# The opening of the first attention: order of loads, splits and normalisations, the selector rows, and GpSimd's row

## The chip, the cores and the metric

The kernel runs on one Trainium2 chip, on all 8 cores of it, with one program. Each core has its own copy of the inputs, in its own order of batches, and writes the rows of its own batch; no instruction waits for another core. The metric is the device time of the slowest core in microseconds.

## The reference

Eight batches of 256 tokens with 128 features go through four layers of cross-attention and a feed-forward part. The change touches the first attention alone:

```python
def _layernorm(x, axis=-1, eps=1e-05):
    m = jnp.mean(x, axis=axis, keepdims=True)
    v = jnp.var(x, axis=axis, keepdims=True)
    return (x - m) / jnp.sqrt(v + eps)

def _L0_xattn_ref(x, context, Wq, Wk, Wv, Wo, bo):      # H = 16 heads of 8
    q = (x @ Wq.T).reshape(b, s, H, hd).transpose(0, 2, 1, 3)
    k = (context @ Wk.T).reshape(b, s, H, hd).transpose(0, 2, 1, 3)
    v = (context @ Wv.T).reshape(b, s, H, hd).transpose(0, 2, 1, 3)
    att = jax.nn.softmax(jnp.einsum('bhqd,bhkd->bhqk', q, k) * scale, axis=-1)
    o = jnp.einsum('bhqk,bhkd->bhqd', att, v)
    return o.transpose(0, 2, 1, 3).reshape(b, s, c) @ Wo.T + bo

x = x + _L0_xattn_ref(_layernorm(x, axis=-1), ctx_1024, ...)
x = x + _L0_ffn_ref(_layernorm(x, axis=-1), ...)        # experts over all tokens
# then attention and feed-forward of layers 1 to 3
```

## The kernel before

Every core computes the first attention for all eight batches (`attention_all`, line 265), because the experts of the layer after it rank tokens over all of them. From then on a core works mostly on its own batch. The order of every engine's instructions is written out by hand; semaphores join the engines.

Scores need more than bfloat16 can hold, so q and k are split into three bfloat16 parts each (`split`: copy, subtract, copy, subtract, copy), the parts are written to DRAM (`write_parts`, six blocks for k and six for q by `K_BLOCKS` and `Q_BLOCKS`, each in three issues) and read back as stacks of 96 rows, one per head, in two halves (`load_stacks`). A head's scores are one bfloat16 product of such stacks. Rows 96 to 127 of the stack of k are selector rows (`own_rows`), by which the negated row maximum, itself in three parts, is added in the same product. Stacks live in two buffers, u = 0 and 1, in turn.

The work of a batch: LayerNorm of x (`Norm`: `take_stats` on VectorE, `take_root` on ScalarE, `take_inverse` and `scale`, then transposes on TensorE with `tensor` and the copy out of PSUM on ScalarE with `scalar`), q and k (`project_qk`), their split, sixteen score products for the maxima alone (`max_scores`, L456) reduced on VectorE (`head_max`, L741), the maxima split on GpSimd (`split_max`, L854 and L859), turned on TensorE (`turn_max`, L463) and copied into the stack of q on ScalarE (`take_max`, L643), then sixteen score products again (`scores`, L479), exponentials on ScalarE (L675), the weighing of values (`weigh`, L497), and the output projection. `step(b)` on each engine interleaves the sixteen heads of batch b with the maxima of batch b+1, four heads behind (`LAG`), and with odd pieces at given heads (`QK_AT`, `NORM_AT` and so on). GpSimd's row of step b is: second half of the maxima of b, values of b+1, split of q and k of b+2, normalisation of b+4 (`PREPARED` = 4), first half of the maxima of b+1, bias.

The opening, ahead of step 0, is a chain of its own. SyncE loads ctx of batches 0 and 1, wk, x of batches 0 and 1, wq, and the rest of x, then writes k of batch 0 and loads its stacks, then wv, wo, bo and the rest of ctx. TensorE makes k of batch 0 (L580), runs nine products that only keep it busy (`keep_warm`, L159), transposes xn of batch 0 (L254), makes q of batch 0 (L587), and, when VectorE has split it (L731 to L734), places it: q of batch 0 doesn't go through DRAM, but a product with a 0/1 table for each pair of heads and each part puts it where a stack has it (`place`, L431), and ScalarE copies it out (L707). VectorE splits k of batch 0, measures and normalises batches 0 and 1 (L197, L201, L226, L237), measures 2 and 3, splits q, measures 4 to 7, then reduces the maxima of twelve heads, with the normalisation of batches 2 and 3 behind the ninth and tenth. GpSimd makes the tables, clears the second buffer of the stacks of k (L846) and `nparts`, copies the selector rows into that buffer in two halves (L900), clears `vaug` (L903), and then splits batch 1. ScalarE spreads the selector rows into the first buffer (L665) and takes all square roots.

## Time and profile before

| what | us |
|---|---|
| median of three runs (lowest, highest) | 429.7 (427.6, 430.81) |
| the profiled execution, device time of its slowest core | 431.42 |
| its span, core 5, from first to last instruction | 429.7 |
| spans of the other cores | 423.2 to 426.3 |
| busy in the span of core 5: PE, ACT, DVE, POOL | 380.2, 267.9, 235.7, 158.8 |

Instructions are named by engine, line and tile: PE is TensorE, PEld its weight loads, DVE is VectorE, ACT ScalarE, POOL GpSimd, SP SyncE, and SPq SyncE's issues of DMAs. A timeline row has the start, the duration of the merged instructions, and in brackets the idle time before it with what ended it. The granted clock is TensorE's, as a share of full speed.

### The profile page before, as it was taken

The numbers are of one execution on the slowest core, as the hardware profiler recorded it, in microseconds if no ns is written. First come the engines' busy times: TensorE is split into PE (matmuls) and PEld (weight loads), VectorE is DVE, ScalarE is ACT, GpSimd is POOL, SyncE is SP. The second block draws the span as 40 slices with busy tenths as digits, with TensorE's granted clock in tenths as the row PEclk, the third lists the DMA queues.
The fourth block names the chain that finished last, engine by engine and source line by source line (L and its number), as shares of the span: only waits on it lengthen the run. The fifth ranks groups of instructions, "written<-read, shape, count | busy, mean of one in ns | idle before, by whom it ended". The sixth has DMA issues, their size and how long they took to land. (4 is left out here: it accounts for less than half of the span.)

```text
span 429.7 us, 8558 instructions; the slowest of 8 cores (423.2 to 429.7 us)
## 1 busy us (share of the span) xinstructions
PE 380.2 (88%) x3013; PEld 267.0 (62%) x3013; DVE 235.7 (55%) x750; ACT 267.9 (62%) x570; POOL 158.8 (37%) x349
## 2 busy tenths in 40 slices
PE   4498999999899989999898989997987888999996
PEld 1375665666555634687884645884753443689996
DVE  5876787886768815198565613256727652302233
ACT  5168878878768875786853765732660475899300
POOL 7455375375342214379863251721232020000000
PEclk9689999999989999999999999999999999999999
DMA  6523645645458101901105941005120000000000
GB/s 171 129 73 76 165 134 150 154 146 149 130 169 227 75 2 22 325 36 48 27 2 154 376 165 43 2 0 175 67 66 11 2 0 2 5 2 1 2 2 13
DMA packets 39793, 37.56 MB, mean 87 GB/s; under 512 B 3731, under 2 KB 36678, under 8 KB 38726
## 3 DMA queue, kind: packets, MB, share of 16 engines
q1 hardware_dynamic: 39750, 37.01, 29.0%
q8 instruction: 24, 0.39, 0.4%
q14 instruction: 19, 0.16, 0.1%
HBM read 29.78 MB, written 7.21 MB: 86 GB/s over the span
## 5 line engine op out<-in xcount | busy, mean ns | idle before, releaser
L741 DVE TENSOR_REDUCE a_nmax<-bank 128x2 f32<-128x512 f32 x128 | 82.7, 686 | 29.4 <-PE bank L456 29.0
L675 ACT ACTIVATE a_probs<-bank 128x512 f32<-128x512 f32 x128 | 70.3, 605 | 11.7 <-PE bank L479 10.7
L1706 PE MATMUL bank<-xnT,expert_weights 128*128 128x256 f32 x324 | 74.5, 383 | 0.8 <-ACT xnT L261 0.5
L1706 PEld LDWEIGHTS bank<-xnT,expert_weights 128*128 128x128 f32 x324 | 59.9, 190 | 12.7 <-ACT ctxT L1823 2.8
L1725 PE MATMUL bank<-expert_weights,f_hidden 128*128 128x128 f32 x452 | 52.6, 276 | 1.5 <-ACT f_scaled_out L1850 0.9
L1725 PEld LDWEIGHTS bank<-expert_weights,f_hidden 128*128 128x128 f32 x452 | 51.9, 192 | 2.4 <-POOL f_hidden L2029 1.1
L456 PE MATMUL bank<-ks,qs 96*128 96x256 bf16 x256 | 50.0, 277 | 3.5 <-DMA ks<-a_k_dram 2.4
L479 PE MATMUL bank<-qs,ks 128*128 128x256 bf16 x256 | 49.1, 276 | 3.1 <-ACT qs L643 3.0
L159 PE MATMUL bank<-identb 128*128 128x512 bf16 x158 | 42.0, 394 | 2.0 <-DVEq L115 1.1
L2029 POOL TENSOR_TENSOR f_hidden<-ctxT 128x256 f32<-128x256 f32 x49 | 35.6, 745 | 17.3 <-ACT ctxT L1823 15.4
L497 PE MATMUL bank<-a_probs,vaug 128*32 128x256 f32 x512 | 35.0, 392 | 4.9 <-ACT a_probs L675 4.9
L479 PEld LDWEIGHTS bank<-qs,ks 128*128 128x128 bf16 x256 | 20.1, 97 | 21.7 <-ACT a_probs L675 14.2
L1369 ACT ACTIVATE a_probs<-bank 128x512 f32<-128x512 f32 (+1 forms) x48 | 26.2, 564 | 11.6 <-PE bank L1250 7.7
L1982 DVE SCALAR_TENSOR_TENSOR x<-bank,f_W,x 128x128 f32<-128x128 f32 x56 | 17.1, 346 | 27.5 <-PE bank L1725 27.2
L1818 ACT ACTIVATE f_hidden<-bank,f_b 128x256 f32<-128x256 f32 x64 | 27.7, 476 | 5.7 <-PE bank L1706 5.6
L456 PEld LDWEIGHTS bank<-ks,qs 96*128 96x128 bf16 x256 | 23.7, 99 | 10.6 <-DMA ks<-a_k_dram 3.0
L1822 ACT ACTIVATE ctxT<-bank 128x256 f32<-128x256 f32 x49 | 19.2, 392 | 13.4 <-PE bank L1706 8.2
L159 PEld LDWEIGHTS bank<-identb 128*128 128x128 bf16 x158 | 15.1, 101 | 18.4 <-issue 3.6
L854 POOL TENSOR_SCALAR a_nparts<-a_nmax 128x16 bf16<-128x16 f32 x16 | 3.4, 213 | 59.7 <-DVE a_nmax L741 59.4
L1423 DVE TENSOR_REDUCE a_nmax<-bank 128x2 f32<-128x512 f32 x32 | 20.5, 689 | 8.2 <-PE bank L1215 4.7
L497 PEld LDWEIGHTS bank<-a_probs,vaug 128*32 128x32 f32 x512 | 13.7, 110 | 17.8 <-ACT a_probs L675 7.1
L643 ACT ACTIVATE qs<-bank 32x512 bf16<-32x512 bf16 x32 | 18.6, 585 | 7.1 <-PE bank L463 6.4
(337 smaller groups left out, 627.3 us busy)
## 6 DMA issues: line engine op xcount, KB each, us to landing
expert_weights<-in_f_weights SPq DMA_DIRECT2D x8, 1024.0 KB, 12.3
expert_weights<-in_f_weights SPq DMA_DIRECT2D x8, 792.0 KB, 6.5
ks<-a_k_dram SPq DMA_DIRECT2D x32, 96.0 KB, 3.8
expert_weights<-in_f_weights SPq DMA_DIRECT2D x4, 768.0 KB, 11.0
qs<-a_q_dram SPq DMA_DIRECT2D x14, 192.0 KB, 3.5
a_k_dram<-a_parts SPq DMA_DIRECT2D x8, 192.0 KB, 2.3
a_q_dram<-a_parts SPq DMA_DIRECT2D x7, 192.0 KB, 2.1
ks<-a_k_dram SPq DMA_DIRECT2D x6, 192.0 KB, 3.3
```

What stands on the lines that cost most here:

```text
L159: pe.matmul(chip.psum[bank][:, :], chip.identb[:, :], chip.identb[:, :].unsqueeze(1).to_broadcast([P, CHUNK // P, P]), start=True, stop=True)
L456: i = pe.matmul(bank[:, t * S:(t + 1) * S], q[:, t * P:(t + 1) * P], k, start=True, stop=True)
L479: i = pe.matmul(bank[:, t * S:(t + 1) * S], k[:, t * P:(t + 1) * P], q, start=True, stop=True)
L497: i = pe.matmul(c.psum[PVB][32 * j:32 * j + 32, columns], c.vaug[:, u, t, h, :], probs[:, h % (2 * QUARTER), t * S:(t + 1) * S], start=(t ...
L675: act.activation(probs[:, h % (2 * QUARTER), :], c.psum[SCB[(H * b + h) % len(SCB)]][:, :], ACT.Exp, scale=SCALE).then_inc(exp_done, 1)
L741: dve.tensor_reduce(nmax[:, h // 8, :, h % 8], c.psum[MAXB[h % 2]][:, :].rearrange("p (t k) -> p t k", t=2), AXX, ALU.max, negate=True).th ...
L1369: act.activation(probs[:, h % (2 * QUARTER), 0:n_exp], c.psum[SCB[h % 2]][:, 0:n_exp], ACT.Exp, scale=SCALE).then_inc(exp_done, 1)
L1423: i = dve.tensor_reduce(nmax[:, h // 8, :, h % 8], bank[:, :].rearrange("p (t k) -> p t k", t=2), AXX, ALU.max, negate=True)
L1706: ins = pe.matmul(bank[:, k * OWN_COLUMNS:(k + 1) * OWN_COLUMNS], w[:, e, b, :], c.xnT[:, 0:OWN_COLUMNS], start=True, stop=True)
L1725: ins = pe.matmul(c.psum[DOWN_BANKS[e % len(DOWN_BANKS)]][:, t * D:(t + 1) * D], hidden[:, (HB * e + i) % RING, t * P:(t + 1) * P], w[:, e ...
L1818: act.activation(hidden[:, n % RING, :], bank[:, 0:OWN_COLUMNS], ACTF, bias=b1[:, e, i:i + 1]).then_inc(up_taken, 1)
L2029: pool.tensor_tensor(hidden[:, n % RING, :], act_out[:, n % SLOTS, :], linear[:, n % SLOTS, :], ALU.mult).then_inc(hidden_done, 1)
```

## The change

- SyncE: ctx and x of batch 0 come as pieces of their own ahead of those of batch 1, wv comes with them. Parts of q and k are written to DRAM as each is made, q and k in turn, and no longer behind the whole split. The selector rows of the second buffer are copied from the first one by one DMA, ahead of the writes of batch 1.
- TensorE: six idle products and not nine at first, two more ahead of placing; placing goes part by part as VectorE makes them; batch 0's q and the values use other banks; the values of the first group are made behind head 5. The transposes of batches 2 and 3 leave the opening: batch 2's come at head 2 of step 0, batch 3's at head 12 of step 0, and each later one a step later than before (`PREPARED` = 3).
- ScalarE: the copy of batch 0's transposes stands ahead of the root of batch 1; the exponential's table is loaded right behind that root; the six roots of batches 2 to 7 are gone.
- VectorE: batch 1 is measured behind the normalisation of batch 0; only batches 2 and 3 are measured ahead of the maxima, behind the split of q; 4 to 7 are measured at head 7 of steps 0 to 3; `vaug` is cleared here.
- GpSimd: it waits for both first normalisations ahead of its clearing of the second buffer; it takes the powers (variance plus epsilon, to the power -0.5) of batches 2 and 3 and scales 2 ahead of the split of batch 1 and 3 behind the values; powers and scaling of batches 4 to 7 stand at the end of its row in steps 0 to 3.

The lines that matter, indentation reduced:

```diff
-STACK_BANKS, V_BANKS = SCB + (PVB,), (SCB[1], SCB[2], TAIL, PVB)
+STACK_BANKS, V_BANKS = SCB + (PVB,), (TAIL, SCB[1], SCB[2], PVB)
...
-V_AFTER = (7, 8, 9, 11)
+V_AFTER = (5, 8, 9, 11)
...
-FIRST_WARM = 9
-PREPARED = 4
+FIRST_WARM, SPLIT_WARM = 6, 2
+PREPARED, MEASURED, FIRST_NORM_AT, STATS_AT = 3, 4, 2, 7
...
-        if b == 0:
-            sp.wait_ge(k0_split, 1)
-        else:
-            sp.wait_ge(split_done, b)
-        sides = ((1, k_dram, K_BLOCKS), (0, q_dram, Q_BLOCKS))
-        for n, where, blocks in sides[:1] if b == 0 else sides:
-            for first, count, part, step in blocks:
-                if step:
-                    src = parts[:, part:part + count, n, :]
-                else:
-                    src = parts[:, part:part + 1, n, :].to_broadcast([P, count, S])
-                sp.dma_start(where[u, :, first:first + count, :], src).then_inc(split_out, 16)
+        def write(n, where, block):
+            first, count, part, step = block
+            if step:
+                src = parts[:, part:part + count, n, :]
+            else:
+                src = parts[:, part:part + 1, n, :].to_broadcast([P, count, S])
+            sp.dma_start(where[u, :, first:first + count, :], src).then_inc(split_out, 16)
...
+        for made in range(PARTS):
+            if b:
+                sp.wait_ge(split_done, PARTS * (b - 1) + made + 1)
+            else:
+                sp.wait_ge(k0_split, made + 1)
+            write(1, k_dram, K_BLOCKS[PARTS - 1 - made])
+            if b:
+                write(0, q_dram, Q_BLOCKS[made])
...
-    load_ctx(0)
+    sp.dma_start(c.ctxT[:, 0:S], dram["ctxT"][:, 0:S]).then_inc(ctx_first, 16)
...
-    load_x(0)
+    sp.dma_start(c.x[:, 0:OWN, :], xs[:, 0:OWN, :]).then_inc(x_first, 16)
...
+    sp.dma_start(c.x[:, OWN:tiles, :], xs[:, OWN:tiles, :]).then_inc(x_in[0], 16)
+    sp.dma_start(c.ctxT[:, S:CHUNK], dram["ctxT"][:, S:CHUNK]).then_inc(ctx_in[0], 16)
+    sp.dma_start(wv[:, :], dram[f"{tag}_wv"]).then_inc(wv_in, 16)
...
-    for name, tile in (("wv", wv), ("wo", wo)):
-        sp.dma_start(tile[:, :], dram[f"{tag}_{name}"]).then_inc(weights_in, 16)
+    sp.dma_start(wo[:, :], dram[f"{tag}_wo"]).then_inc(weights_in, 16)
...
+    sp.wait_ge(own_rows_spread, 2)
+    sp.dma_start(c.ks[EXTRA:P, 1, :, :], c.ks[EXTRA:P, 0, :, :]).then_inc(own_rows_in, 16)
...
-    def place(g):
...
-        for part in range(PARTS):
-            i = pe.matmul(c.psum[STACK_BANKS[g // 2]][0:EXTRA, (g % 2) * S:(g % 2 + 1) * S],
-                          c.place[:, g, part, :], first_parts[:, part, :], start=(part == 0), stop=(part == PARTS - 1))
-        if g % 2:
+    def place(g, part):
...
+        i = pe.matmul(c.psum[STACK_BANKS[g // 2]][0:EXTRA, (g % 2) * S:(g % 2 + 1) * S],
+                      c.place[:, g, part, :], first_parts[:, part, :], start=(part == 0 and g % 2 == 0),
+                      stop=(part == PARTS - 1 and g % 2 == 1))
+        if g % 2 and part == PARTS - 1:
...
-            pe.wait_ge(k0_split, 1)
+            pe.wait_ge(k0_split, PARTS)
...
-            pe.wait_ge(v_copied, h)
+            pe.wait_ge(v_copied, h + 1)
...
-            pe.wait_ge(norm.copied, PREPARED)
+            pe.wait_ge(stack_copied, 1)
...
-            pe.wait_ge(own_rows_in, 2)
+            pe.wait_ge(own_rows_in, 16)
...
+            if first and h == FIRST_NORM_AT:
...
+                pe.wait_ge(mT_read, 2)
+                for g in range(2, PREPARED):
+                    norm.tensor(pe, c.xn, g, AUX, norm.normed, g - 2)
...
-    pe.wait_ge(ctx_in[0], 16)
+    pe.wait_ge(ctx_first, 16)
...
-    pe.matmul(c.psum[SCB[0]][:, 0:S], wq[:, :], c.xnT[:, 0:S], start=True, stop=True).then_inc(q0_ready, 1)
+    pe.matmul(c.psum[PVB][:, 0:S], wq[:, :], c.xnT[:, 0:S], start=True, stop=True).then_inc(q0_ready, 1)
...
+    keep_warm(c, pe, MAXB[0], SPLIT_WARM)
...
-    pe.wait_ge(q0_split, 1)
-    for g in range(4):
-        place(g)
+    for part in range(PARTS):
+        pe.wait_ge(q0_split, part + 1)
+        for g in range(4):
+            place(g, part)
+    pe.wait_ge(ctx_in[0], 16)
...
-            place(h + 4)
-        if h == 6:
...
-            pe.wait_ge(weights_in, 16 * 3)
+            for part in range(PARTS):
+                place(h + 4, part)
...
+            if h == V_AFTER[0]:
+                pe.wait_ge(wv_in, 16)
...
-        if h == 10:
...
-            pe.wait_ge(stack_copied, 1)
-            for g in range(2, PREPARED):
-                norm.tensor(pe, c.xn, g, SCB[0], norm.normed, g - 2)
+    pe.wait_ge(weights_in, 16 * 2)
...
-        at_least(act, split_done, b - 1)
+        at_least(act, split_done, PARTS * (b - 1))
...
+            if first and h == FIRST_NORM_AT:
+                norm.scalar(act, 2, AUX, 0, PREPARED - 2)
...
-    for half in range(2):
-        spread_own_rows(half)
+    spread_own_rows(0)
...
+    norm.scalar(act, 0, MAXB[0])
...
-    norm.scalar(act, 0, MAXB[0])
...
+    act.activation(warm[:, :], own_rows[:, 0:1], ACT.Exp)
...
+    spread_own_rows(1)
...
-    for g in range(2, norm.groups):
-        norm.take_root(act, g, LN_EPS)
...
-    act.activation(warm[:, :], own_rows[:, 0:1], ACT.Exp)
-    for g in range(3):
+    take_values(0)
+    for g in range(1, 3):
...
-    norm.scalar(act, 2, SCB[0], 0, PREPARED - 2)
...
-        chain(dve.tensor_copy(dst[:, 0, :], src))
-        dve.tensor_tensor(dst[:, 1, :], src, dst[:, 0, :], ALU.subtract)
+        dve.tensor_copy(dst[:, 0, :], src).then_inc(done, 1)
+        dve.wait_ge(done, 1)
+        dve.tensor_tensor(dst[:, 1, :], src, dst[:, 0, :], ALU.subtract).then_inc(done, 1)
...
+        dve.wait_ge(done, 2)
...
+            if h == STATS_AT and b + MEASURED < B:
+                dve.wait_ge(x_in[(b + MEASURED) // 2], 16)
+                norm.take_stats(dve, b + MEASURED, c.x)
...
-        dve.wait_ge(x_in[0], 16)
+        dve.wait_ge(x_in[0] if b else x_first, 16)
...
-    for b in range(2):
...
-    for b in range(2, B):
-        if b == 4:
-            dve.wait_ge(q0_ready, 1)
-            split(c.psum[SCB[0]][:, 0:S], first_parts, q0_split)
+    dve.wait_ge(q0_ready, 1)
+    split(c.psum[PVB][:, 0:S], first_parts, q0_split)
+    for b in range(2, MEASURED):
...
+    dve.memset(c.vaug[:, :, :, :, :], 0.0).then_inc(values_cleared, 1)
+    dve.wait_ge(values_cleared, 1)
+    dve.memset(c.vaug[:, :, :, :, HD:HD + 1], 1.0).then_inc(values_cleared, 1)
...
-        if h in (8, 9):
-            norm.normalise(dve, h - 6, c.x, c.xn)
-    dve.wait_ge(norm.rooted, norm.groups)
-    later = slice(PREPARED * OWN, TILES)
-    dve.reciprocal(norm.rstd[:, later], norm.rstd[:, later]).then_inc(norm.inverted, 1)
...
+    pool.wait_ge(norm.normed, 2)
...
+    chain(pool.memset(power[:, :], -0.5))
...
-            pool.wait_ge(q0_split, 1)
-        split(qk[:, :, :], rest[:, :, :], [parts[:, n, :, :] for n in range(PARTS)], split_done)
+            pool.wait_ge(q0_split, PARTS)
+        src = qk[:, :, :]
+        for n in range(PARTS):
+            pool.tensor_scalar(parts[:, n, :, :], src, 1.0, 1.0, ALU.mult, ALU.mult).then_inc(split_done, 1)
+            if n < PARTS - 1:
+                pool.wait_ge(split_done, PARTS * (b - 1) + n + 1)
+                chain(pool.tensor_tensor(rest[:, :, :], src, parts[:, n, :, :], ALU.subtract))
+                src = rest[:, :, :]
...
-    def normalise(b):
...
-        pool.wait_ge(norm.inverted, PREPARED + 1)
-        norm.scale(pool, b, c.x, c.xn)
+    def take_power(b, n):
...
+        every = slice(OWN * b, OWN * (b + n))
+        pool.wait_ge(norm.spread, b + n)
+        chain(pool.tensor_scalar(spreads[:, every], norm.st[:, every, 1], LN_EPS, None, ALU.add))
+        chain(pool.tensor_tensor(norm.rstd[:, every], spreads[:, every], power[:, 0:1].to_broadcast([P, OWN * n]),
+                                 ALU.pow))
...
-    for half in range(2):
-        pool.tensor_scalar(c.ks[EXTRA:P, 1, 8 * half:8 * half + 8, :], own_rows[EXTRA:P, :].unsqueeze(2)
-                           .to_broadcast([MROWS, PAIRS, S]), 1.0, 1.0, ALU.mult, ALU.mult).then_inc(own_rows_in, 1)
-        pool.wait_ge(own_rows_in, half + 1)
-    pool.memset(c.vaug[:, :, :, :, :], 0.0).then_inc(values_cleared, 1)
-    pool.wait_ge(values_cleared, 1)
-    pool.memset(c.vaug[:, :, :, :, HD:HD + 1], 1.0).then_inc(values_cleared, 1)
+    take_power(2, MEASURED - 2)
+    for b in range(2, PREPARED):
+        norm.scale(pool, b, c.x, c.xn)
...
-    pool.wait_ge(weights_in, 16 * 3)
+    norm.scale(pool, PREPARED, c.x, c.xn)
...
+    pool.wait_ge(weights_in, 16 * 2)
...
-        if b + PREPARED < B:
-            normalise(b + PREPARED)
...
+        if b + MEASURED < B:
+            take_power(b + MEASURED, 1)
+            norm.scale(pool, b + MEASURED, c.x, c.xn)
```

## Rows read from the trace of the kernel before

**Rows 1.** Spans and granted clock of the cores.

```profile
core 1: 425.8 us, clock 0.992
...
core 5: 429.7 us, clock 0.984
```

**Rows 2.** Timeline (start, us, instruction, [idle before]): next stage begins, cores 1 and 5.

```profile
160.24 0.49 DVE L1874 BATCH_NORM_STATS2 f0n_parts<-x 128x6 f32<-128x128 f32 x2 [0.25 <-PEq L115]
...
164.79 0.49 DVE L1874 BATCH_NORM_STATS2 f0n_parts<-x 128x6 f32<-128x128 f32 x2 [0.25 <-PEq L115]
```

**Rows 3.** Windows, core 5, one step: us; PE, PEld, DVE, ACT, POOL busy; clock, DMA, GB/s.

```profile
49.60:65.60 16.00, 14.88 (x152) 10.05 (x152) 12.17 (x29) 13.14 (x27) 8.89 (x19) 1.00 0.52 144
```

**Rows 4.** Timeline of core 1, the opening.

```profile
6.97 0.48 DVE L197 BATCH_NORM_STATS2 a0n_parts<-x 128x6 f32<-128x128 f32 x2
...
7.76 0.30 ACT L209 ACTIVATE a0n_rstd<-a0n_st,eps 128x2 f32<-128x2 f32 x1 [1.34 <-DVE a0n_st L201]
...
8.47 0.64 DVE L237 TENSOR_SCALAR xn<-x,a0n_st,a0n_rstd 128x128 f32<-128x128 f32 x2
...
9.88 0.38 ACT L261 ACTIVATE xnT<-bank 128x256 f32<-128x256 f32 x1 [1.17 <-PE bank L254]
...
11.12 0.42 DVE L731 CAST a_first_parts<-bank 128x256 bf16<-128x256 f32 x1
...
11.19 1.78 SPq L395 DMA_DIRECT2D ks<-a_k_dram  x4
...
12.37 1.60 DVE L734 TENSOR_TENSOR a_first_parts<-a_rest,a_first_parts 128x256 bf16<-128x256 f32 x1
...
14.11 2.76 PE L431 MATMUL bank<-a_first_parts,place 128*96 128x256 bf16 x12 [2.81 <-DVE a_first_parts L734]
...
18.18 5.00 DVE L741 TENSOR_REDUCE a_nmax<-bank 128x2 f32<-128x512 f32 x8 [1.58 <-PE bank L456]
...
18.64 0.62 POOL L854 TENSOR_SCALAR a_parts<-a_qk 128x512 bf16<-128x512 f32 x1 [2.81 <-ACT a_qk L636]
...
23.16 3.34 SPq L379 DMA_DIRECT2D a_k_dram<-a_parts  x3
...
27.97 0.39 PE L479 MATMUL bank<-qs,ks 128*128 128x256 bf16 x2
```

**Rows 5.** Timeline of core 5, from its first scores.

```profile
33.42 0.39 PE L479 MATMUL bank<-qs,ks 128*128 128x256 bf16 x2
...
42.95 1.58 POOL L237 TENSOR_SCALAR xn<-x,a0n_st,a0n_rstd 128x128 f32<-128x128 f32 x2
...
43.48 2.77 DVE L741 TENSOR_REDUCE a_nmax<-bank 128x2 f32<-128x512 f32 x4 [0.69 <-PE bank L456]
...
52.74 0.21 POOL L854 TENSOR_SCALAR a_nparts<-a_nmax 128x16 bf16<-128x16 f32 x1 [5.52 <-DVE a_nmax L741]
...
118.89 0.39 PE L456 MATMUL bank<-ks,qs 96*128 96x256 bf16 x2 [2.02 <-DMA ks<-a_k_dram]
```

**Rows 6.** Timeline of core 5, the opening.

```profile
9.45 2.21 DVE L237 TENSOR_SCALAR xn<-x,a0n_st,a0n_rstd 128x128 f32<-128x128 f32 x2
...
9.68 3.87 POOL L900 TENSOR_SCALAR ks<-a_own_rows 32x2048 bf16<-32x2048 bf16 x2
...
11.76 3.74 DVE L237 TENSOR_SCALAR xn<-x,a0n_st,a0n_rstd 128x128 f32<-128x128 f32 x2
...
13.61 1.80 POOL L903 MEMSET vaug<- 128x2048 f32 x1
...
23.10 0.69 DVE L741 TENSOR_REDUCE a_nmax<-bank 128x2 f32<-128x512 f32 x1 [2.44 <-PE bank L456]
```

**Rows 7.** Windows of core 1, PE alone: us, busy, granted clock, DMA share, GB/s.

```profile
14.00:16.00 2.00, 1.89 (x9) 0.50 0.65 133
```

**Rows 8.** Timeline of core 1, wait for the second batch's stacks.

```profile
34.03 0.50 PE L456 MATMUL bank<-ks,qs 96*128 96x256 bf16 x2 [2.59 <-DMA ks<-a_k_dram]
```

**Rows 9.** DMA issues of the page: KB each, median us to landing.

```profile
ks<-a_k_dram SPq DMA_DIRECT2D x32, 96.0 KB, 3.8
```

9 lines of the change are left out of this document (6 added, 3 removed).

## Prediction

> **What bounds the kernel now.** I read the view of all cores first. The metric is the slowest core's time; in the profiled execution that is core 5 with a span of 429.7 us, while core 1 has 425.8 [rows 1]. The execution's own time is 431.42 us, 1.7 above the span, and the median of three runs is 429.7, so this execution lies 1.7 above the median. No instruction waits for another core. Next I asked where the first attention ends on each: the next stage starts at 164.79 on core 5 and at 160.24 on core 1 [rows 2]. From there to the end of the span both need the same, 264.9 and 265.6 us. So the whole spread between cores is made in the first attention, and what the change saves there arrives in the span unchanged.
>
> Inside it there are eight steps of 16.0 us. In one of them TensorE is busy 14.9, ScalarE 13.1, VectorE 12.2 and GpSimd 8.9 us [rows 3]: the steps are close to TensorE's own work, and the change takes none of that away. What it can shorten is the stretch before the first scores (27.97 on core 1, 33.42 on core 5 [rows 4, 5]) and the waits for stacks.
>
> Why do two cores with one program differ by 5.5 us there? On core 1 the pair of VectorE scalings of batch 0 takes 0.64 us [rows 4]. On core 5 the pair takes 2.21 and the pair of batch 1 3.74 [rows 6]. They run beside GpSimd's two copies of the selector rows (9.68 to 13.55) and its clearing of vaug (13.61 to 15.41), and the last scaling ends at 15.50, 0.09 after that clearing. Core 5 got its inputs about 1 us later and lost that race. Core 1 pays as well, once: the last operation of the split of q0 takes 1.60 us at 12.37, ending at 13.97 [rows 4], just after GpSimd's copies there. The Trainium skill (SBUF — State Buffer, "Who interferes with whom") says the same of a VectorE operation that uses both ports, or reads two SBUF inputs: it and a GpSimd instruction exclude each other for a whole instruction. By that rule the trace agrees. The rule also says that a memset on VectorE does not contend here, so by it the moved clearing costs its own length and blocks nobody.
>
> A second loss is TensorE's clock: on core 1 it is granted 0.50 (1.2 instead of 2.4 GHz) in 14 to 16 us [rows 7], after the engine had nothing for 2.81 us, so twelve placing products take 2.76 us [rows 4]. The third is a wait for the second batch's stacks, 2.59 us on core 1 at 34.03 [rows 8]; on core 5, late anyway, hardly any.
>
> **The change part by part (core 1's times, the uncontended chain).** Front loads: the same bytes in smaller pieces, two more issues, and wv ahead. A queue issue is about 0.45 us (four in 1.78 [rows 4]), so SyncE is 1.35 later, at about 5.6, still before the first part of k0 exists. I count nothing gained for the smaller first pieces (0 to 0.5).
>
> VectorE to the first split: statistics of batch 0 start at 6.97, the root runs 7.76 to 8.06 [rows 4]. Reciprocal, gaps and scaling are 0.25 + 0.64, so xn of batch 0 is ready at 8.95. Before, 9.11 (8.47 + 0.64) led to a copied transpose at 10.26 (9.88 + 0.38): 1.15, now 10.1. ScalarE takes batch 1's root only after that copy: 0.35, then 0.85 for reciprocal and scaling: 11.3. The q0 product is ready 0.86 after the copy (11.12 less 10.26 before), at 10.96, so VectorE is the later one. The split needs 1.7 us unblocked (11.12 to 12.37 plus 0.43): 13.0, against 13.97. The wait of GpSimd for both normalisations keeps its 1.8 us memset of keys out of this stretch; behind it on GpSimd are only nparts, the powers and batch 2's scaling, needed later.
>
> VectorE then measures batches 2 and 3 (0.79 each [rows 4]) and clears vaug, 1.80 as on GpSimd [rows 6] plus 0.3 for the ones: 13.0 + 1.6 + 2.1 = 16.7. Four statistics of batches 4 to 7 (3.2 us) leave the opening.
>
> TensorE: two parts are placed while the third is split; at full clock the last four products are 0.5, and k and q of batch 1 with the first score 1.3 (16.87 to 18.18 before): 14.8. At half clock it is about 16.5. The two warm products fill the hole that held core 1's clock down, so I take full clock; either way VectorE is later. Batch 0's stacks: SyncE began loading at 11.19, 4.2 us after the split of k0 had ended (statistics begin at 6.97), and the same x loads still stand ahead of its writes; I keep this start (up to 1.4 earlier). Half 0 is issued by 12.15 and lands 3.8 later, the median of all such loads [rows 9]: 16.0. The first maximum is therefore bound by VectorE at 16.7, against 18.18 on core 1. Core 5's inputs are 1 us later (9.45 against 8.47 for the first scaling), so 17.7 there against 23.10 [rows 6]: 5.4 saved.
>
> From the first maximum to the first scores core 1 takes 9.8 us (27.97 less 18.18). Transposing and copying batches 2 and 3, two VectorE normalisations and ScalarE's six roots leave it. I count 0.9 of it, the shortest piece of the chain that had to be waited for on TensorE; bounds 0 and 1.8. 8.9 remain: first scores at 25.6 on core 1 and 26.6 on core 5, against 33.42: 6.8 saved. GpSimd must fit under it: the power, an operation this trace does not show (nearest rows: 0.21 for 16 elements, 0.79 for 128, half of 1.58; I take 0.4 with its addition), a scaling of 1.58 [rows 5] and the split of batch 1, 4.5 us (18.64 to 23.16, where SyncE's writes start [rows 4]), end at about 21.1 (statistics at 14.6, then 0.4, 1.6 and 4.5), and the eighth maximum is at 21.7: covered, with 0.6 to spare. ScalarE's second spreading (1.9) ends at 13.8, before the first stack copy is due.
>
> Copying the selector rows by a DMA removes 3.87 us of GpSimd. It costs one issue and waits in SyncE's queue ahead of batch 1's writes, but both halves are spread by 13.8, before SyncE arrives. The rows are wanted only in step 1. Zero; if its cover went, 3 to 4 us.
>
> Batch 1's stacks: the split is written part by part, so after its last part only two issues remain of six: 1.0 instead of 3.0 us. Writes issued by 22.1, landed about 1.3 later, first half issued by 24.7, landed 3.8 later [rows 9]: 28.5. It is wanted 3.9 after the first scores, 29.5. I leave 0.3 us of wait. Bounds: 0, and 2.6 as on core 1 now.
>
> Steps. From first scores to the next stage core 5 takes 131.4, of which 2.4 are stack waits [rows 2, 5]: 128.9 clean. Added: transposes of batches 2 and 3 on TensorE inside steps, 0.8 (0 to 2, since batch 2's copy on ScalarE stands between step 0's exponentials and TensorE's next projection); statistics at head 7 of four steps, 0.79 each, into a VectorE gap of 0.69 [rows 5]: 0.1 each, 0.4 (0 to 3). GpSimd's normalisation moves to the end of its row, where it idles 5.52 us [rows 5]: zero. Sum 130.4 with the 0.3 above.
>
> Core 5: 26.6 + 130.4 = 157.0. It also had a random wait of 2.02 us for stacks at 118.89 [rows 5]; earlier writes give two microseconds of margin, but the weights' loads share the queue. I let the slowest of eight cores keep half of it: 158.0. That is 6.8 below 164.8: 431.4 less 6.8 is 424.6. Since the executions shown lie at 427.6 to 431.4 and part of the gain is that of an unlucky core, I say **424.5 us**, 1.2% under the median.
>
> **The rivals.** *A, the stacks keep the gain.* SyncE's three writes took 3.34 us on core 1, where three issues are 1.4 [rows 4], with nothing of its own to wait for. If such a stall stays, batch 1's stacks land at 30.4, TensorE waits 0.9 to 2.6 us and loses its clock for a while (0.7): 424.5 + 2.5 = 427.0. For it: core 1 waits 2.59 there now [rows 8]. Against it: the order was six issues behind one split.
>
> *B, the slowest core is made in the steps.* Only the gain of an ordinary core arrives, about 2.4 at the start (27.97 to 25.6), and a core with a full stall of 2 us and a clock dip (1 us) sets the time: 427.5.
>
> *C, better still.* Earlier parts end all stack waits in the steps and the moved transposes fall into holes: 424.5 less 1.0, 0.8, 0.4 and 0.3: 422.0.
>
> *D, slower than before: the power on GpSimd is slow.* Its place: ahead of batch 1's split in the opening, and at the end of four rows. With P us per power the opening loses P less 1.0 (0.4 counted, 0.6 to spare); each row loses what P plus 1.9 (scaling and gaps) exceeds 5.5. From P = 4.5 the gain of 6.9 is gone (3.5 and four times 0.9), at P = 6 the time is 424.5 + 5.0 + 9.6 = 439. For it: the trace has no such operation. Against it: its operation on 16 elements takes 0.21 us [rows 5]. The Trainium skill (GPSIMD Engine Reference, "Instruction dispatch") states about 6 us for the first call of a freshly loaded function; by that, paid once, the time would be near 429.5. No first use on GpSimd in these rows shows such a gap.
>
> **How the numbers follow.** Forecast 0.54, own range 421.5 to 427; A 0.16; B 0.13; C 0.11; D 0.05. The case of the page's first call gets 0.01, under no change. Faster by over 1% is under 425.4, slower over 434.0; 1% is about what a measurement of this kernel can tell from no change. Faster: three quarters of the forecast, C and a little of A: 0.41 + 0.11 + 0.03 = 0.55. Slower: D, 0.05. The same: 0.40. The range 420.5 to 428.8 takes in C, A, B and the bounds of the unknown costs but D.
>
> **What would show it.** Right: VectorE's scalings of batches 0 and 1 at 0.3 each on all cores, no 1.60 us operation in the split of q0; granted clock 1.00 from 12 to 18 us; first maximum at 16 to 18 on every core, waiting for VectorE and not for a stack; first scores at 25 to 27; powers under 1.2 us; next stage at 155 to 158.5, with the spread between cores halved. Wrong: a first score matmul released by a ks DMA (the stacks of batch 0 are then the bound), a wait for stacks of over 1 us in step 0, GpSimd's maxima split later than VectorE's eighth maximum, or steps longer than 16.2 us in the first four.

## The result, and the profile after

The changed kernel takes 424.05 us in the median (423.3 to 425.3), the kernel before 429.64 (427.6 to 430.8) beside it: a ratio of 0.9877, with a 95% interval of 0.984 to 0.991. I had said 424.5. Now and then an execution runs with the four cores of a die at a lower granted clock and some per cent longer; such executions are left out of all medians and ratios. The execution that was profiled took 425.31 us, 1.7 above its longest span, as before. The spans of the cores:

```profile
core 1: 420.0 us, clock 0.992
core 2: 417.9 us, clock 0.995
...
core 5: 420.1 us, clock 0.999
core 6: 423.6 us, clock 0.994
```

The slowest core is now core 6. The next stage starts on these four at 155.12, 152.93, 154.21 and 158.98. These are the timelines' rows for cores 1, 5 and 6; the first two answer to [rows 2]:

```profile
155.12 0.48 DVE L1902 BATCH_NORM_STATS2 f0n_parts<-x 128x6 f32<-128x128 f32 x2 [0.25 <-PEq L115]
...
154.21 0.48 DVE L1902 BATCH_NORM_STATS2 f0n_parts<-x 128x6 f32<-128x128 f32 x2 [0.25 <-PEq L115]
...
158.98 0.49 DVE L1902 BATCH_NORM_STATS2 f0n_parts<-x 128x6 f32<-128x128 f32 x2 [0.25 <-PEq L115]
```

From there to the end of the span core 6 needs 264.6 us and core 1 264.9, what the cores needed before [rows 2]: nothing behind the first attention changed. In the rest of this document a kernel is described by three means over its eight cores, from their timelines: the first maximum, the first scores, and the start of the next stage, with the latest core's beside it. A "stack wait" is TensorE's idle time, from the first scores on, that a DMA of ks ended.

| kernel | first maximum | first scores | next stage, mean | latest | step-0 stack waits |
|---|---|---|---|---|---|
| before | 20.21 | 30.07 | 160.79 | 164.79 | 0 to 2.6 |
| after | 16.76 | 25.94 | 155.43 | 158.98 | 0 to 3.1 |

The mean gain is 5.4 us, and 4.1 of it is there at the first scores; the stack waits of all steps are 0.4 shorter in the mean (1.66 against 2.11), and what is left of the steps is 0.8 shorter. The opening of core 1, beside [rows 4]:

```profile
6.45 0.48 DVE L197 BATCH_NORM_STATS2 a0n_parts<-x 128x6 f32<-128x128 f32 x2
...
7.78 0.60 DVE L237 TENSOR_SCALAR xn<-x,a0n_st,a0n_rstd 128x128 f32<-128x128 f32 x2
...
9.71 0.60 DVE L237 TENSOR_SCALAR xn<-x,a0n_st,a0n_rstd 128x128 f32<-128x128 f32 x2
...
11.47 0.43 DVE L752 TENSOR_TENSOR a_first_parts<-a_rest,a_first_parts 128x256 bf16<-128x256 f32 x1
...
11.70 2.39 PE L441 MATMUL bank<-a_first_parts,place 128*96 128x256 bf16 x12
...
12.81 1.78 SPq L401 DMA_DIRECT2D ks<-a_k_dram  x4
...
13.39 0.23 POOL L919 TENSOR_SCALAR a_spreads<-a0n_st 128x4 f32<-128x4 f32 x1 [0.37 <-DVE a0n_st L201]
13.60 1.76 DVE L828 MEMSET vaug<- 128x2048 f32 x1 [0.38 <-issue]
13.70 1.04 POOL L920 TENSOR_TENSOR a0n_rstd<-a_spreads,a_power 128x4 f32<-128x4 f32 x1
...
15.69 0.38 PE L467 MATMUL bank<-ks,qs 96*128 96x256 bf16 x2 [0.73 <-DMA ks<-a_k_dram]
...
16.10 3.74 DVE L759 TENSOR_REDUCE a_nmax<-bank 128x2 f32<-128x512 f32 x6 [0.49 <-PE bank L467]
...
17.00 0.62 SPq L421 DMA_DIRECT2D ks<-ks  x1
...
22.65 1.16 PE L457 MATMUL bank<-a_wv,ctxT 128*128 128x128 f32 x8 [1.25 <-DMA ctxT<-in_ctxT]
...
27.84 0.38 PE L490 MATMUL bank<-qs,ks 128*128 128x256 bf16 x2
```

Its clock behind the wait for ctxT:

```profile
24.00:26.00 2.00, 2.00 (x12) 0.50 0.90 263
```

What to see: both pairs of scalings are 0.60 long and the last operation of the split 0.43, where it was 1.60; placing begins at 11.70 instead of 14.11. Then part of the gain is lost. VectorE has cleared vaug by 15.6 and idles 0.49 us ahead of the maximum at 16.10, because TensorE's first matmul with ks waits 0.73 us for a DMA. At 22.65 TensorE waits again, 1.25 us, for ctxT, whose loads were issued from 15.59 on, and from 24 to 27 us its clock stands at 0.50. So 11.7 us lie between first maximum and first scores, where the undisturbed cores have 8.7: the first scores are at 27.84, hardly before the 27.97 of [rows 4]. Core 5, with [rows 5, 6] as its counterpart, has no such wait before its first scores:

```profile
8.39 0.60 DVE L237 TENSOR_SCALAR xn<-x,a0n_st,a0n_rstd 128x128 f32<-128x128 f32 x2
...
10.58 0.60 DVE L237 TENSOR_SCALAR xn<-x,a0n_st,a0n_rstd 128x128 f32<-128x128 f32 x2
...
11.87 1.78 SPq L401 DMA_DIRECT2D ks<-a_k_dram  x4
...
16.08 2.80 SPq L421 DMA_DIRECT2D ks<-ks  x1
...
16.79 0.63 DVE L759 TENSOR_REDUCE a_nmax<-bank 128x2 f32<-128x512 f32 x1
...
31.01 0.39 PE L467 MATMUL bank<-ks,qs 96*128 96x256 bf16 x2 [1.13 <-DMA ks<-a_k_dram]
```

Its scalings take 0.60 each, where they took 2.21 and 3.74, its first maximum is at 16.79 instead of 23.10, and its first scores at 25.71 instead of 33.42. The last row is its wait for batch 1's stacks, 1.13 us. The view of windows on core 1, granted clock third from the end, answers to [rows 7]:

```profile
12.00:14.00 2.00, 2.00 (x13) 0.61 0.10 29
14.00:16.00 2.00, 1.27 (x8) 1.00 0.78 163
```

In 12 to 14 us the clock is 0.61 here, 0.50 on cores 0, 2 and 7, and 1.00 on the other four; from 16 to 22 us it is 1.00 on all eight. Core 4's row is odd: the clock is given as 1.00, but its twelve placing products take the 2.77 us that they take on cores 0 and 2 at 0.50. A step of 16 us on core 2, as in [rows 3]:

```profile
48.00:64.00 16.00, 14.99 (x157) 10.37 (x155) 13.13 (x34) 13.43 (x27) 10.18 (x22) 1.00 0.52 150
```

GpSimd is busy 1.3 us more of it (8.89 in [rows 3]) and VectorE 1.0 us; TensorE the same within about 0.1. Last, the wait that sets the slowest core. Core 6, and its clock in the same stretch:

```profile
17.23 0.38 PE L467 MATMUL bank<-ks,qs 96*128 96x256 bf16 x2 [2.58 <-DMA ks<-a_k_dram]
...
33.08 0.57 PE L467 MATMUL bank<-ks,qs 96*128 96x256 bf16 x2 [2.56 <-DMA ks<-a_k_dram]
```

```profile
30.00:32.00 2.00, 0.52 (x4) 1.00 0.89 221
32.00:34.00 2.00, 0.93 (x5) 0.79 0.60 162
34.00:36.00 2.00, 2.00 (x19) 0.50 0.58 173
36.00:38.00 2.00, 1.57 (x14) 0.86 0.44 131
```

It waits 2.58 us for batch 0's stacks and 2.56 for batch 1's, and behind the second its clock stands at 0.50 for some 3 us. Taking the stack waits out of the time from first scores to next stage leaves 127.3 or 127.4 us on cores 1, 2, 4, 5 and 7, whose longest wait was 1.47, and 128.3, 128.5 and 129.1 on cores 0, 3 and 6, with 3.12, 1.91 and 2.56. In this profile the three longest waits thus cost 1.0 to 1.8 us beside themselves. Length alone does not decide it: behind core 1's 1.25 us above the clock fell, while in another profile of the same kernel (a8 below) core 6 waited 2.11 us, kept 1.00 and needed 127.3 us for its steps. What decides it is not shown. The median time to landing of the half-size ks loads is 3.9 us on the page, as the 3.8 of [rows 9].

### The profile page after: what moved, and what is told of

It reads as the page before. It is cut to its first block and busy times, and to the rows that moved or that the text cites. A ratio compares the mean times of both kernels' runs of the same rounds, so it can differ in the third digit from the quotient of the medians.

```text
span 423.6 us, 8563 instructions; the slowest of 8 cores (417.9 to 423.6 us)
## 1 busy us (share of the span) xinstructions
PE 376.6 (89%) x3012; PEld 265.7 (63%) x3012; DVE 231.4 (55%) x745; ACT 266.6 (63%) x565; POOL 162.1 (38%) x360
## 5 line engine op out<-in xcount | busy, mean ns | idle before, releaser
L467 PEld LDWEIGHTS bank<-ks,qs 96*128 96x128 bf16 x256 | 23.8, 98 | 13.3 <-issue 4.5
L2010 DVE SCALAR_TENSOR_TENSOR x<-bank,f_W,x 128x128 f32<-128x128 f32 x56 | 17.0, 346 | 27.5 <-PE bank L1753 27.3
```

The lines of the kernel that those rows point to most:

```text
L467: i = pe.matmul(bank[:, t * S:(t + 1) * S], q[:, t * P:(t + 1) * P], k, start=True, stop=True)
```

## The experiments

All ratios are against the kernel before on the same chip (434.02, 436.32, 431.39 and 430.67 us in the four sets), with 95% intervals in brackets.

| run | time | ratio | first max. | first scores | next stage | latest |
|---|---|---|---|---|---|---|
| set 1: rows later (a1) | 426.87 | 0.981 [0.976, 0.986] | 16.94 | 26.26 | 154.32 | 156.65 |
| x later (a2) | 425.46 | 0.978 [0.973, 0.983] | 16.03 | 24.67 | 153.07 | 154.94 |
| both (a3) | 426.10 | 0.980 [0.974, 0.987] | 16.10 | 24.74 | 152.97 | 155.07 |
| copies wait (b1) | 432.07 | 0.995 [0.992, 0.998] | 19.65 | 29.57 | 159.18 | 160.21 |
| set 2: changed kernel (a8) | 432.20 | 0.990 [0.984, 0.996] | 16.89 | 26.05 | 155.09 | 159.60 |
| whole writes (a4) | 433.25 | 0.992 [0.989, 0.996] | 16.72 | 26.22 | 157.67 | 162.08 |
| row middle (a7) | 433.70 | 0.993 [0.991, 0.996] | 16.68 | 26.11 | 157.93 | 161.06 |
| GpSimd copies (a9) | 431.27 | 0.988 [0.984, 0.992] | 16.62 | 29.33 | 156.80 | 157.16 |
| set 3: changed kernel (c3) | 425.45 | 0.986 [0.983, 0.988] | 17.14 | 26.88 | 156.57 | 158.16 |
| both (c2) | 422.33 | 0.979 [0.976, 0.981] | 16.25 | 24.89 | 153.08 | 157.66 |
| clearing on GpSimd (a5) | 424.68 | 0.985 [0.982, 0.988] | 17.12 | 27.07 | 156.28 | 160.53 |
| set 4: rows in the gap (d1) | 422.93 | 0.980 [0.976, 0.984] | 16.36 | 24.99 | 153.41 | 158.64 |

Times are medians in us. The stage times are those of one profiled execution each, and the "latest" column is made by whichever core had an unlucky transfer in it; the means and the waits carry the readings. The changed kernel was profiled three times, and its mean start of the next stage was 155.43, 155.09 and 156.57: two profiles can differ by 1.5 us with no change in the kernel.

**Is the queue what holds the stacks? (a1, a2, a3)** The changed kernel's SyncE issues the selector rows' DMA ahead of batch 1's writes, and three x loads ahead of batch 0's. The view of DMA issues of core 0 between 16 and 22 us, the core with the slowest writes, shows how long what is queued there takes (KB each, us from issue to landing):

```profile
ctxT<-in_ctxT SPq DMA_DIRECT2D x2, 256.0 KB, 8.1
ks<-ks SPq DMA_DIRECT2D x1, 256.0 KB, 8.6
a_q_dram<-a_parts SPq DMA_DIRECT2D x1, 192.0 KB, 7.2
a_k_dram<-a_parts SPq DMA_DIRECT2D x1, 192.0 KB, 5.2
```

a1 moves the selector rows behind batch 1's loads:

```diff
-            sp.wait_ge(own_rows_spread, 2)
-            sp.dma_start(c.ks[EXTRA:P, 1, :, :], c.ks[EXTRA:P, 0, :, :]).then_inc(own_rows_in, 16)
             write_parts(1)
             load_stacks(1)
+            sp.wait_ge(own_rows_spread, 2)
+            sp.dma_start(c.ks[EXTRA:P, 1, :, :], c.ks[EXTRA:P, 0, :, :]).then_inc(own_rows_in, 16)
```

> The changed kernel with the DMA of the selector rows behind the loads of batch 1's stacks. In the changed kernel that DMA took 8.6 us and batch 1's writes, queued behind it, 5 to 7 us in place of about 2, so the stacks came late on seven cores (waits of 0.7 to 3.1 us in step 0). Theory 'the copy in front': it alone held the writes up. Then the writes land in 2 to 3 us, the loads of the stacks start by 24 (25.0 to 27.6 now), the wait in step 0 is under 0.5 us on every core, and the mean start of the next stage falls from 155.4 to about 153.5. Rival 'bytes in front': the 0.77 MB of context and the x loads ahead of them were it; then the writes still take 4 us or more and the next stage starts within 0.5 us of 155.4. Time: 422.5 by the first, 424 by the second.

a2 leaves one chunk of x in front and loads the other two behind batch 1's stacks:

```diff
-            for g in range(1, CHUNKS):
-                load_x(g)
+            load_x(1)
...
             load_stacks(1)
+            load_x(2)
+            load_x(3)
```

> The changed kernel with the loads of x of batches 4 to 7 (0.5 MB) taken from the front and put behind the loads of batch 1's stacks; they are first needed at head 7 of step 0. 'Bytes in front': the stacks of batch 0 begin loading near 9.5 in place of 11.8 to 13.0, the first maximum no longer waits for a ks DMA (0.3 to 2.6 us now on six cores) but for VectorE, at about 15.8 to 16.3 on every core, the context comes earlier, and batch 1's writes land in 3 us. The next stage starts 1.5 us earlier in the mean (154). 'The copy in front': the first maximum comes earlier all the same, but the writes of batch 1 still take 5 to 7 us and the wait in step 0 stays at 1 to 3 us or grows; next stage 155. If VectorE at head 7 waits for x there, that shows as a wait for an x DMA in step 0.

a3 does both, with the selector rows between the two chunks.

> Both moves at once: x of batches 4 to 7 and the selector rows' DMA behind the loads of batch 1's stacks. If each has its own share, the next stage starts at 152.5 in the mean and the time is 421.5; if one of the two holds all of it, this is as the better of the two alone. A rival cost: step 1 waits for the selector rows or head 7 of step 0 for x, each then seen as a wait for that DMA.

On core 0 of a1 the same writes land in a third to a half of the time:

```profile
ctxT<-in_ctxT SPq DMA_DIRECT2D x1, 256.0 KB, 4.7
a_q_dram<-a_parts SPq DMA_DIRECT2D x1, 192.0 KB, 3.0
a_k_dram<-a_parts SPq DMA_DIRECT2D x1, 192.0 KB, 2.0
```

Batch 1's loads then begin at 23.97 instead of 27.63, and the stack waits of step 0 are 0.22, 0, 0.41, 0, 0, 0.16, 2.24 and 0.31 us on cores 0 to 7, where they were 3.12, 0, 1.47, 1.91, 1.44, 1.13, 2.56 and 0.69. Not every core is so clean: on core 5 the writes still took 3.3 to 4.9 us, beside ctxT loads of about 8. And on core 1 the opening was worse, ahead of anything that a1 changes: SyncE needed 5.37 us to issue k0's three writes, TensorE waited 5.24 us for batch 0's stacks, and the first maximum came at 19.30. In a2, with the selector rows in front again, it is batch 0 that gains; core 0's queue:

```profile
4.16 0.43 SPq L357 DMA_DIRECT2D x<-in_x  x1
5.49 1.62 SPq L376 DMA_DIRECT2D a_k_dram<-a_parts  x3
10.14 1.79 SPq L401 DMA_DIRECT2D ks<-a_k_dram  x4
```

The loads of batch 0's stacks begin at 9.4 to 10.4 us on the eight cores instead of 11.8 to 13.0, no first maximum waits for a stack any more, and the first scores come 1.3 us earlier. But batch 1's writes took 2.8 to 5.2 us on core 0, and step-0 waits of up to 2.19 remain. a3 has both effects, with single waits of 2.13, 1.23 and 1.12 left. Over all eight cores:

| kernel | batch 1's writes, mean to landing | step-0 stack waits, mean |
|---|---|---|
| changed kernel, three profiles | 4.70, 4.56, 4.57 | 1.54, 1.37, 1.58 |
| rows later (a1) | 3.62 | 0.42 |
| x later (a2) | 2.73 | 0.90 |
| both (a3), and once more (c2) | 2.14, 2.04 | 0.60, 0.54 |

So both theories were right in part. Taking x away helps the writes more than taking the selector rows away, in part because everything behind it, the selector rows' DMA too, is then issued some 2.5 us earlier; the waits shrink more with a1 all the same, as its first scores come 1.6 us later than those of a2. The next stage starts 1.1 us earlier in the mean with a1, and 2.4 with a2 and with a3, than in the changed kernel's first profile. The 2.4 is clear of all three profiles of the changed kernel; the 1.1 is not, and by stage and time a3 is not told apart from a2. Whether the writes wait for their turn in the queue, or share the DMA engines with what was issued ahead of them, these runs do not separate.

**Rows copied by GpSimd (a9, beside a8).** a8 is the changed kernel on this chip. a9 is the same with the DMA copy taken out and GpSimd copying ahead of the powers:

```diff
-            sp.wait_ge(own_rows_spread, 2)
-            sp.dma_start(c.ks[EXTRA:P, 1, :, :], c.ks[EXTRA:P, 0, :, :]).then_inc(own_rows_in, 16)
...
-                    pe.wait_ge(own_rows_in, 16)
+                    pe.wait_ge(own_rows_in, 2)
...
+            for half in range(2):
+                pool.tensor_scalar(c.ks[EXTRA:P, 1, 8 * half:8 * half + 8, :], own_rows[EXTRA:P, :].unsqueeze(2)
+                                   .to_broadcast([MROWS, PAIRS, S]), 1.0, 1.0, ALU.mult, ALU.mult).then_inc(own_rows_in, 1)
+                pool.wait_ge(own_rows_in, half + 1)
             take_power(2, MEASURED - 2)
```

> The changed kernel itself once more, as the base of this set of runs on one chip. Ratio to the kernel before 0.975 to 0.99; mean first maximum at 16.8, first scores at 25.9, next stage at 155.4 with waits for stacks of 0.7 to 3.1 us in step 0.

> The changed kernel with the selector rows of the second buffer copied by GpSimd again (two of 1.9 us, behind its clearings and ahead of the powers), and no DMA for it. 'Copy by DMA pays': batch 1's split ends 3.9 us later, at about 25.5, the first scores move from 25.9 to 28 to 29, and one operation of q0's split or the statistics may meet the copies; next stage 156.5 to 158. Rival 'the DMA costs as much as it saves': its 8.6 us hold batch 1's writes up, so without it the writes land in 2 us and the loads of the stacks start near the same 26 to 27 as now; next stage within 1 us of 155.4.

The copies delay the first scores by 3.3 us (29.33 against 26.05), but stack waits are gone on six cores (0.19 and 0.81 on the others), and batch 1's writes, issued later, land in 2.1 us in the mean. So the next stage is only 1.7 later in the mean, and the eight cores start it between 156.4 and 157.2. The time does not tell the two kernels apart (431.27 against 432.20, intervals overlapping). In this pair of profiles the copy by DMA bought 1.7 us in the mean core, beside c3's 156.57 only 0.2, and nothing that the metric, a slowest core, shows.

**Writing part by part (a4).** Every write waits until all three parts are split:

```diff
-                        sp.wait_ge(split_done, PARTS * (b - 1) + made + 1)
+                        sp.wait_ge(split_done, PARTS * b)
...
-                        sp.wait_ge(k0_split, made + 1)
+                        sp.wait_ge(k0_split, PARTS)
```

> The changed kernel, but a batch's parts are written only when all three are made (the same six DMAs, every one waiting for the whole split). Theory 'earlier issues pay': batch 1's stacks start loading up to 2 us later than in the changed kernel, the wait in step 0 grows by 1 to 2 us on every core, later steps see waits of 0.2 to 1 us, next stage 1.5 to 2 us later. Rival 'the queue sets it': behind the selector rows' DMA the writes land when that is through, whenever they were issued, so the loads start at the same time and the next stage stays within 0.5 us.

First maximum and first scores stay; step-0 stack waits grow to 0.61 to 4.03 us (mean of all stack waits 2.99 against 1.36 in a8), and the next stage is 2.6 us later in the mean (1.1 beside c3's profile). The loads of batch 1's stacks begin only 0.5 us later than in a8 (27.3 against 26.8 in the mean of the cores), since the later writes land faster, in 2.7 us against 4.6. Core 5:

```profile
35.04 0.61 PE L467 MATMUL bank<-ks,qs 96*128 96x256 bf16 x2 [4.03 <-DMA ks<-a_k_dram]
```

The whole time moves by 1.0 us, less than it can tell apart here.

**GpSimd's row (a7).** The powers and the normalisation of batch b + 4 stand behind the split of q and k instead of at the row's end:

```diff
                 if b + 2 < B:
                     split_qk(b + 2)
+                if b + MEASURED < B:
+                    take_power(b + MEASURED, 1)
+                    norm.scale(pool, b + MEASURED, c.x, c.xn)
                 if b + 1 < B:
                     split_max(b + 1, 0)
                 add_bias(b)
-                if b + MEASURED < B:
-                    take_power(b + MEASURED, 1)
-                    norm.scale(pool, b + MEASURED, c.x, c.xn)
```

> The changed kernel with the powers and normalisations of batches 4 to 7 in the middle of GpSimd's row, between the split of q and k and the first half of the next batch's maxima, where the normalisation stood before. They cost 0.23 + 0.73 + 1.58 us and gaps, 2.7 in all. If the place matters, the maxima's split of steps 0 to 3 is late by up to 2.5 us, TensorE waits for the turned maximum, and the next stage comes 2 to 8 us later. Rival 'covered anyway': GpSimd had 0.3 us of idle there with the 1.6 us normalisation in place, and TensorE turned the result 0.8 us later, so at 1.1 us more work only 0.5 us a step shows, 2 us in all or less.

Stack waits out, the steps take 130.6 us in the mean against 127.7 in a8. What the order does shows in the waits of core 7 between 28 and 100 us, first in this kernel, then in the changed one (us in total, times, longest):

```profile
ACT qs L658 <- PE bank L474: 5.5, 4, 1.6
...
PE bank L474 <- POOL a_nparts L875: 2.1, 3, 0.7
```

```profile
ACT qs L658 <- PE bank L474: 2.9, 4, 0.7
```

The maxima's split is 2.8 us later (0.23, 0.73 and 1.58 us and the gaps between them stand ahead of it), TensorE waits for it before it spreads the maxima, and ScalarE for that. The whole time, 433.70 against 432.20, is later by less than the intervals leave open; the reading rests on the steps of the eight cores.

**The shared port by itself (b1).** The kernel before, with one wait that keeps GpSimd's selector-row copies behind VectorE's two normalisations:

```diff
+        pool.wait_ge(norm.normed, 2)
         for half in range(2):
             pool.tensor_scalar(c.ks[EXTRA:P, 1, 8 * half:8 * half + 8, :], own_rows[EXTRA:P, :].unsqueeze(2)
```

> The kernel before with one wait more: GpSimd's copies of the selector rows wait for both first normalisations of VectorE, as the changed kernel's clearing does. 'Port' theory: VectorE's four scalings take 0.3 us each on all eight cores, the 2.2 and 3.7 us pairs of cores 5 and 7 are gone, but the last operation of q0's split now meets the copies and takes 1 to 2 us on all cores. The first maximum comes at 19 to 20 on every core, and the slowest core loses its 4 us lag: 427 in place of 429.7. Rival 'late inputs': cores that get their inputs late stay late by all of it, the first maximum still spreads from 18 to 23, time 429.7.

```profile
8.47 0.64 DVE L237 TENSOR_SCALAR xn<-x,a0n_st,a0n_rstd 128x128 f32<-128x128 f32 x2
...
12.27 1.84 DVE L734 TENSOR_TENSOR a_first_parts<-a_rest,a_first_parts 128x256 bf16<-128x256 f32 x1
```

These are rows of core 5. In the kernel before every core was hit once or twice: the pair of batch 1 took 1.99 to 3.99 us on seven cores, on cores 5 and 7 that of batch 0 took 2.21 and 2.19 as well, and core 1 had its 1.60 in the split. Here the long scalings are gone on every core (0.60 to 0.89 a pair), and the block moves to the last operation of the split of q0, 1.65 to 1.84 us on all eight, where seven cores had 0.43 and core 1 had 1.60. The cores' ends draw together, 160.21 at the latest instead of 164.79, and the time falls by 0.5% [0.2, 0.8]. In the profiles one wait gives 1.6 us in the mean core and 4.6 in the latest; the median time, 432.07 against 434.02, has 2.0 of it. The latest core's 4.6 is in part chance: core 5 of the kernel before also had a wait of 2.02 in its steps [rows 5].

**Where vaug is cleared (a5, beside c3).** GpSimd clears it ahead of the powers, VectorE not at all.

```diff
-            dve.memset(c.vaug[:, :, :, :, :], 0.0).then_inc(values_cleared, 1)
...
+            pool.memset(c.vaug[:, :, :, :, :], 0.0).then_inc(values_cleared, 1)
...
             take_power(2, MEASURED - 2)
```

> The changed kernel with vaug cleared by GpSimd again, behind its other clearings and ahead of the powers, and nothing in its place on VectorE. 'VectorE was the limit': the first maximum comes up to 1 us earlier where the stacks are there (16.0 at best), but batch 1's split ends 2 us later (23.5) and the first scores move from 26.0 to about 27.5; next stage 1 us later. Rival 'the stacks are the limit anyway': the first maximum stays at 16.8, as it waits for batch 0's stacks, and only GpSimd's delay shows, 1.5 to 2 us.

> The changed kernel as the base of this set: ratio to the kernel before 0.985 to 0.992, next stage at 155.2 in the mean, slowest core at 157 to 160.

424.68 against 425.45, the first maximum at 17.12 against 17.14: no difference. VectorE is 1.9 us freer, and on six cores the first matmul with ks waits 0.34 to 2.60 us for the stacks instead. Of the 1.5 to 2 us by which both theories had GpSimd's clearing delay the first scores, 0.2 show beside c3 (27.07 against 26.88) and 1.0 beside a8 (26.05).

**Is the best version better, and what is left? (c2, d1)** c2 is a3 once more, on the chip of c3.

> Once more the version with x of batches 4 to 7 and the selector rows' DMA behind the loads of batch 1's stacks, with more rounds and beside the changed kernel on one chip. By the first look next stage at 153.0 in the mean against 155.2: 0.4 to 0.8% under the changed kernel. Rival: the difference between the chips of the first two sets made it look better, and here both have the same ratio to the kernel before.

422.33 against 425.45; 0.9786 [0.976, 0.981] against 0.9856 [0.983, 0.988]: the intervals do not overlap, and the two moves in SyncE's queue together are worth 0.7%. By set 1, x alone may well be worth as much. Single waits stay in it too, one of 2.68 us on core 5, which makes the 157.66. In d1 x is late as in a2, and the selector rows are copied by GpSimd, in its idle time behind batch 3's normalisation:

```diff
             take_v(0, 0)
             norm.scale(pool, PREPARED, c.x, c.xn)
+            pool.wait_ge(norm.normed, PREPARED + 1)
+            for half in range(2):
+                pool.tensor_scalar(c.ks[EXTRA:P, 1, 8 * half:8 * half + 8, :], own_rows[EXTRA:P, :].unsqueeze(2)
...
```

The wait makes GpSimd finish its own scaling before it copies.

> The changed kernel with x of batches 4 to 7 loaded behind batch 1's stacks, and the selector rows copied by GpSimd behind its scaling of batch 3, in the 3.8 us that it idles at the start of step 0 (from about 26 us): neither a DMA nor work ahead of the split of batch 1. If the two causes found so far are all there is, first maximum 16.1, first scores 24.8, waits in step 0 under 0.5 us on most cores, next stage at 152.5 in the mean, ratio to the kernel before 0.976 to 0.979. Rival 'the place isn't free': the copies end near 30, GpSimd's split of step 0's maxima is late and the split of batch 2 with it, step 0 or 1 grows by 0.5 to 1.5 us, and the ratio is 0.980 to 0.984, no better than with the DMA moved back (0.979).

It is as fast as c2 in its ratio, 0.980, and the place is free: on the six cores with waits of at most 0.5 us the steps take 127.2 to 127.4 us. Seven cores start the next stage at 151.3 to 154.1; core 0 does at 158.64:

```profile
31.66 0.61 PE L466 MATMUL bank<-ks,qs 96*128 96x256 bf16 x2 [3.14 <-DMA ks<-a_k_dram]
```

```profile
26.51 0.97 SPq L401 DMA_DIRECT2D ks<-a_k_dram  x2
...
28.00 2.65 SPq L401 DMA_DIRECT2D ks<-a_k_dram  x2
```

Neither the selector rows nor the late x stood in front of these stacks, and the writes were issued in 0.33 to 0.49 us each; still the second pair of loads needed 2.65 us to be issued, where the first needed 0.97, and TensorE waited 3.14 us. This remainder (single cores, other ones in each run) is not explained: whether other cores' traffic or this core's own ctxT loads hold it was not tried.

## Why the prediction came out, and where its steps did not

**What held.** The race between GpSimd's copies and VectorE was the source of the slow cores [rows 4, 6]: b1 shows it alone, and the change ends it on every core. The Trainium skill (SBUF — State Buffer, "Who interferes with whom") states this lock for VectorE operations that use both ports, and for those with two SBUF inputs beside a GpSimd instruction that reads SBUF. The trace agrees with both kinds, the scaling (0.60 alone, 2.21 and 3.74 on core 5 before, beside the copies and the clearing behind them) and the subtraction that ends the split (0.42, and 1.84 beside the copies of b1). It agrees for the memset too: VectorE clears vaug in 1.76 us on core 1, and the power (1.04) and scaling (1.58, as in [rows 5]) that GpSimd runs beside it lose nothing. What is saved in the first attention arrives whole in the span. The first scores came at 25.94 in the mean (25.6 and 26.6 predicted), 8.6 to 8.9 us behind the first maximum on six cores (8.9 predicted), and the latest next stage at 158.98 (158.0). The spread between cores I wanted halved; it went only from 6.6 us (158.18 to 164.79) to 6.1 (152.93 to 158.98), since waits for the stacks, on other cores in each run, took the place of the race.

**"The first maximum is bound by VectorE at 16.7."** The time was near (16.76 in the mean; 16.10 on core 1, for which the 16.7 was worked out, and 16.79 on core 5, which was to have 17.7), the cause not. VectorE's own chain was done at 15.6 on core 1, 1.1 us before the forecast, and on six of eight cores the first matmul with ks waited 0.28 to 2.58 us for the stacks; on five of them VectorE idled for it. a5, which takes the clearing of vaug from VectorE, leaves the first maximum where it was (17.12 against 17.14). The failing step is "I keep this start" for SyncE's loads at 11.19. They began at 11.8 to 13.0, 1.5 us later in the mean than before (10.7 to 11.3). Core 1 before, then after:

```profile
2.72 1.53 SPq L355 DMA_DIRECT2D x<-in_x  x3
7.08 1.44 SPq L379 DMA_DIRECT2D a_k_dram<-a_parts  x3
```

```profile
4.13 1.77 SPq L357 DMA_DIRECT2D x<-in_x  x3
5.95 1.49 SPq L376 DMA_DIRECT2D a_k_dram<-a_parts  x3
```

The writes of k0 are issued 1.1 us earlier, but the three x chunks ahead of them 1.4 later, behind the smaller first pieces and wv, and the writes take 4.0 to 5.8 us to land where they took 2.3 to 3.1. The prediction had this delay, "SyncE is 1.35 later", and priced it at nothing. That the chunks hold the stacks up, a2 shows: it takes two out, and the loads begin at 9.4 to 10.4. That the later issue is what moved the mean start from 11.05 to 12.54 is argued from the sizes; no run has the old front loads. It isn't the writing part by part, since in a4 the loads begin at 12.0 to 13.3.

**"Zero" for the selector rows' DMA.** I counted its issue and its wait, not its bytes. It took 6.7 to 8.6 us to land, and batch 1's writes behind it 4.7 in the mean (5.2 to 7.2 on core 0), where I had 1.3. The wait of 0.3 us in step 0 became 1.5 in the mean, 3.12 at most. This is rival A in its size (0.9 to 2.6 us and the clock), by what is in flight ahead of the writes and not by the stall of [rows 4] that I named for it. The selector rows are one part of it, which a1 shows (writes 3.6, waits 0.42); the x chunks, which also delay whatever is issued behind them, are another and no smaller one (2.7 and 0.90 in a2).

**The steps: 128.9 clean and 1.2 added.** With the waits out, the undisturbed cores took 127.3. The base was too long: before, the two cores whose waits were shortest have 127.7 and 128.0, and b1's eight cores 127.5 to 128.0, so core 5's 128.9 very likely held what its clock lost behind waits. And the added transposes (0.8) and statistics (0.4) cost nothing that shows. The power at the row's end was costed right, at nothing; a7 prices the other place at 2.9 us.

**The power at 0.4.** Its addition takes 0.23, and the power itself 1.04 for four values per partition and 0.73 for two: 1.3 in the opening. On six cores GpSimd still waits for VectorE's eighth maximum, 0.16 to 1.35 us, and on cores 2 and 5 it has nothing to spare, with first scores 8.6 and 8.9 us behind the first maximum: 0.2 us lost at most. Rival D did not arise. No gap stood ahead of its first call that would answer to the 6 us which the Trainium skill (GPSIMD Engine Reference, "Instruction dispatch") states for a freshly loaded function: on core 1 the addition starts 0.37 us after what it waited for and the power 0.08 after the addition.

**Full clock while placing** held on three cores (3, 5 and 6), where the twelve products took 1.5 to 1.8 us. On the others they took 2.4 to 2.8, against 2.76 on every core before [rows 4], but on core 1 they began 2.4 us earlier.

**The rivals.** B named what sets the slowest core, stack waits and a clock dip in the steps, but had an ordinary core gain only 2.4 us. Core 1 gained 5.1 (160.24 to 155.12), and almost none of it where I looked for it: 0.1 at the first scores, 3.0 by stack waits that are gone, 1.9 by shorter steps. Two of the signs that I had named for a wrong account were there, the first score matmul released by a ks DMA and stack waits of over 1 us in step 0.

So the time came out by misses that cancel, which is luck. Core 6, the slowest: first scores 26.35, steps 127.3, stack waits 3.52 (2.56 and 0.96), clock behind them 1.8: 158.97, the row's 158.98. Predicted: 26.6, 130.1, 0.3 and 1.0: 158.0. The steps were 2.8 us shorter than I had them, the waits 2.2 longer, and 1.8 of clock was not in the sum. The latest core gained 5.8 us and not 6.8 (164.79 to 158.98); the forecast took the 6.8 from 431.4, an execution 1.7 us above its median, and so lies within 0.5 of the new median.
